# A transformer layer with two feed-forward blocks: gate/up weight loads requested by ScalarE instead of SyncE

**Profile.** The page is one execution under the profiler, slowest core; times in us unless marked ns, Lnnn a source line. Parts: engine busy times, 40 slices in busy tenths (PEclk is TensorE's granted clock), DMA queues, the critical chain, the costliest instruction groups (busy, mean ns, idle before and its releaser), DMA issues. The chain is left out here.

```text
span 2615.1 us, 33425 instructions
## 1 busy us (share of the span) xinstructions
PE 2574.4 (98%) x12792; PEld 2123.6 (81%) x12792; DVE 1591.8 (61%) x2312; ACT 763.1 (29%) x1132; POOL 864.6 (33%) x906
## 2 busy tenths in 40 slices
PE   7999999999999999999999999999999999999999
PEld 6888888888888887888788887888788878877887
DVE  6554445544554564564644645776877687676667
ACT  4333333333333231222212212222322332232222
POOL 1344344444444313323333233222222322222223
PEclk9999999999999999999999999999999999999999
DMA  4133333545444437768688687785577558645654
GB/s 167 65 128 118 130 131 112 129 120 137 120 117 128 121 141 274 253 223 322 224 293 277 220 316 228 270 269 193 193 279 259 191 193 289 243 166 221 233 197 137
DMA packets 286027, 511.95 MB, mean 196 GB/s; under 512 B 132944, under 2 KB 181200, under 8 KB 272080
## 3 DMA queue, kind: packets, MB, share of 16 engines
q1 hardware_dynamic: 285904, 510.35, 57.7%
HBM read 406.73 MB, written 103.55 MB: 195 GB/s over the span
## 5 line engine op out<-in xcount | busy, mean ns | idle before, releaser
L423 PE MATMUL ps<-XCh,WU 128*128 128x512 f32 x1512 | 592.0, 392 | 12.7 <-DVE p L1336 6.3
L424 PE MATMUL ps<-XCl,WU 128*128 128x512 f32 x1512 | 589.7, 390 | 0.0
L425 PE MATMUL ps<-XCh,WU 128*128 128x512 f32 x1512 | 589.4, 390 | 0.0
L738 POOL TENSOR_TENSOR hh<-C 128x512 f32<-128x512 f32 x108 | 150.6, 1395 | 824.9 <-ACT C L928 824.9
L729 POOL TENSOR_TENSOR UTl<-hh,UTh 128x512 fp32r<-128x512 f32 x216 | 285.9, 1346 | 320.2 <-ACT UTh L893 320.2
L423 PEld LDWEIGHTS ps<-XCh,WU 128*128 128x128 f32 x1512 | 284.5, 188 | 79.2 <-DVE p L1336 7.6
L423 PE MATMUL ps<-WD,UTh 128*128 128x512 f32 x864 | 338.4, 392 | 10.1 <-DVE res L1262 4.6
L424 PE MATMUL ps<-WD,UTh 128*128 128x512 f32 x864 | 337.0, 390 | 0.0
L425 PE MATMUL ps<-WD,UTl 128*128 128x512 f32 x864 | 336.9, 390 | 0.0
L425 PEld LDWEIGHTS ps<-XCh,WU 128*128 128x128 f32 x1512 | 284.6, 188 | 59.6
L424 PEld LDWEIGHTS ps<-XCl,WU 128*128 128x128 f32 x1512 | 284.6, 188 | 58.8
(11 more groups left out here) (143 smaller groups left out, 3758.0 us busy)
## 6 DMA issues: line engine op xcount, KB each, us to landing
WU<-wu_dram SPq DMA_DIRECT2D x108, 1792.0 KB, 7.3
WD<-wd_dram SPq DMA_DIRECT2D x216, 512.0 KB, 5.5
xT_dram<-stage SPq DMA_DIRECT2D x56, 256.0 KB, 4.3
stage<-xT_dram SPq DMA_DIRECT2D x56, 256.0 KB, 7.3
xt<-L_attn_hidden_states SPq DMA_DIRECT2D x32, 256.0 KB, 2.6
x_dram<-rc SPq DMA_DIRECT2D x32, 256.0 KB, 2.0
wu_dram<-stage SPq DMA_DIRECT2D x64, 128.0 KB, 2.2
wu_dram<-bl SPq DMA_DIRECT2D x64, 128.0 KB, 2.1
```

The costliest lines, as they stand in the source:

```text
L423: pe.matmul(dst, lh, rh, start=start, stop=False, skip_group_check=True)
L424: pe.matmul(dst, lh, rl, start=False, stop=False, skip_group_check=True)
L425: return pe.matmul(dst, ll, rh, start=False, stop=stop, skip_group_check=True)
L738: pool.tensor_tensor(hh[:, s % 2, u, 1], C21[:], C22[:], ALU.mult).then_inc(hh2_ok, 1)
```

**Old kernel.**

- time, median of 3 (range): 2620.3 us (2619.66 to 2621.29)
- profiled execution: time, span: 2616.93 us, 2615.1 us
- TensorE matmul busy: 2574.4 us, 98%
- VectorE busy: 1591.8 us, 61%
- GpSimd busy: 864.6 us, 33%
- ScalarE busy: 763.1 us, 29%
- `WU` loads: 108 of 1792 KB, all by SyncE's queue
- granted TensorE clock: 0.998 of full speed

**Reference program.**

```python
x = hidden_states                                   # (4, 1024, 512) float32
x = x + attn_ref(layernorm(x), ...)                 # retention and a gated MLP, both with residuals
x = x + ffn_ref(layernorm(x), w_gate, w_up, w_down)

# attn_ref(x): h = rmsnorm(x); q, k (8 heads of 64, with rope), v, g (8 heads of 128)
#   o = chunk_retention(q, k, v);  h = (rmsnorm(o) * silu(g)) @ o_w;  residual = h + x
#   gate, y = split(rmsnorm(residual) @ gate_w)     # inner size 1408
#   return residual + (silu(gate) * y) @ down_w
# ffn_ref(x): h = silu(x @ w_gate) * (x @ w_up)      # inner size 2048
#   of each 4 neighbours of h the 2 largest in magnitude are kept
#   return h_sparse @ w_down
```

**Patch.** The request for a unit's `WU` load moves from SyncE's program into ScalarE's, between the silu of the first gate sums and the silu of the second, for n from 0 to 105; the wait for the unit's seventh product moves with it. The first two `WU` loads stay with SyncE, as do all other transfers. In the last unit of a macro the request stands after ScalarE's `turned_round(macro + 1, 0)` and the hidden rounds of `early`. SyncE no longer waits for the unit's seventh product.

```diff
+        def load_up(eng, n):
+            eng.dma_start(WU[:, n % 2].rearrange("p a c j n -> p (a c j n)").bitcast(F32),
+                          wu_dram[weights_at(n)].rearrange("p a c j n -> p (a c j n)")).then_inc(wu_in[n % 2], 16)
@@ SyncE
-            def load_up(n):
-                sp.dma_start(WU[:, n % 2].rearrange("p a c j n -> p (a c j n)").bitcast(F32),
-                             wu_dram[weights_at(n)].rearrange("p a c j n -> p (a c j n)")).then_inc(wu_in[n % 2], 16)
@@
-            load_up(0)
-            load_up(1)
+            load_up(sp, 0)
+            load_up(sp, 1)
@@
-                if n + 2 < UNITS:
-                    sp.wait_ge(prod_ps, 7 * n + 7)
-                    load_up(n + 2)
                 after = downs_after(n)
@@ ScalarE
                 act.activation(sg1[:], ps[:, UA], ACT.Silu).then_inc(sg1_ok, 1)
                 last = n + 1 in MACRO_FIRST and n + 1 < UNITS
                 if last:
                     early, late = downs_between(macro)
                     turned_round(macro + 1, 0)
                     for k in early:
                         hidden_round(k)
+                if n + 2 < UNITS:
+                    act.wait_ge(prod_ps, 7 * n + 7)
+                    load_up(act, n + 2)
                 act.wait_ge(sum_ok, 5 * n + 5)
                 act.activation(C21[:], C21[:], ACT.Silu).then_inc(sg2_ok, 1)
```

**Predicted.** TensorE was taken to bound phases 2 and 3, busy 98% of the span. Of its 4.2 us waiting for gate/up loads, half to three quarters, about 2.5 us, would return: 2617.8 us, range 2614.8 to 2622.0.

**Outcome.** Run time stayed within half a per cent, down by 0.24%.

| | before | after |
|---|---|---|
| time, median of 11 runs (range) | 2619.7 us (2618.49 to 2621.29) | 2613.79 us (2611.34 to 2616.13) |
| profiled execution: time, span | 2616.93 us, 2615.1 us | 2613.44 us, 2611.6 us |

The ratio is 0.9976, 95% interval 0.9968 to 0.9985: the changed kernel is 5.9 us (0.24%) faster, and the interval runs from 3.9 to 8.4 us, which excludes zero and takes in 0.2% (5.2 us).

The account below looks back on a forecast made before the run.

Parts of the forecast that it names:

- where the time lay: First units of phase 2: only TensorE's waits for a gate/up load can be recovered, 4.2 us in two waits.
- the price of a wait: TensorE's two waits in the first units of phase 2: half to three quarters of 4.2 us back, about 2.5 us.
- sharing taken as equal: Early phase 2: gate/up loads in their own queue start at once, but share the 16 engines with the same bytes.
- nothing gained later: Later units have down products between them and loads with room to spare, so nothing is removed there.
- ScalarE's issue: Each unit: about 0.32 us, 35 us in all, fitting in ScalarE's wait for VectorE's sum, 4 us each.
- the slower way: Early loads land in about 14.6 us against 9.5 of room, down weights late at macro ends: about 2630 us; slower 0.07.
- the 15 us forecast for its 1 MB `xr` load: SyncE, no longer waiting for the unit, asks for the 1 MB xr load some 15 us earlier, into the same crowd.

**Why the prediction was wrong.**

**The main cause.** A unit is one set of seven products from one gate/up load. In the first units of phase 2, which have no down products between them (9.5 us a unit), the loads of units 3 and 6 landed 11.0 and 11.1 us after their issue because other transfers stood ahead of them in the one queue, and TensorE waited 1.6 and 2.6 us for them. The change let them land in 9.1 and 8.0 us, and asked for the second about 1 us earlier in its unit. With ScalarE asking for only those first eight loads the kernel took 2614.95 us against 2620.71, 5.8 us faster, nearly the whole 5.9 us of the change; with ScalarE asking for all the others and SyncE for these, it took 2620.44 us, no difference. That the order is enough, without a second queue or more throughput, is shown by the trace of a kernel that kept one queue and put the 1 MB loads behind these two gate/up loads: its first eight units gained 5.94 us, those of the change 5.64. As a whole that kernel was 4.1 us faster; it had also moved down loads ahead of gate/up loads at the four macro ends of phase 2 (where the next 1024 tokens begin), and one of these ends lost 1.98 us.

**Right: where the time lay.** The prediction said that only the waits of TensorE for a gate/up load could be recovered, 4.2 us in two waits in the first units. They fell to 0.4 us.

**Wrong: the price of a wait.** This is the term that failed. The prediction took the 4.2 us of idle time for all that could be won and counted half to three quarters of it, about 2.5 us. In fact 3.8 of 4.2 us went, and a wait cost more than its idle time: unit 6 had waited 2.6 us and gained 4.12. After that wait the granted clock was 0.57 from 1021 to 1025 us, a stretch mostly at the lower of TensorE's two levels (1.2 of 2.4 GHz), and 9 matmuls started where the changed kernel, at 1.00, started 19. At 0.43 us from one start to the next instead of 0.23, these nine cost about 1.7 us (an estimate); with the 3.8 us of waits that makes 5.5. The first eight units gained 5.64 us, more than twice the predicted sum. The Trainium skill (TensorE: Matmul & The Clock Gate, Part 1) says that the clock is halved or whole by how busy the engine has lately been; this trace agrees, with a clock of 0.57 behind a stand of 2.6 us. Behind the other wait, of 1.6 us, the granted clock stayed at 1.00.

**Wrong: sharing taken as equal.** The prediction let the load share the transfer engines with the same bytes and so keep part of its lateness. What happened at unit 6 is an exchange: the gate/up load landed in 8.0 us instead of 11.1, the 1 MB half load in 11.1 instead of 8.0. The prediction did not ask who waits for the other one: only VectorE, 0.7 us, off the path. At unit 3 sharing did cost something, as predicted: 9.1 us beside other loads, where the same load took 7.1 and 7.3 us in two kernels that kept one queue and put the residual loads behind it. But TensorE did not wait for it in either case, and unit 3 gained 1.86 us in both. The Trainium skill (DMA: Bandwidth & Descriptors, Issuing engines are not separate DMA queues) says that transfers asked for by different engines run on the same 16 engines and interleave, and that issuing from several saves only the time of the issue. The trace agrees that no throughput was won, with a median landing of 7.4 us after 7.3. That only the time of the issue is saved is not what was measured here: by the 5.64 us in the first units, a second queue is also worth whatever a load no longer stands behind.

**Doubtful: nothing gained later.** The prediction saw no gain in later units. The two traces have 1.80 us at and around the four macro ends of phase 2, where the request now comes from ScalarE after its hidden rounds: at the first end 2.8 us after the first down load instead of 2.7 us ahead of it. With all but the first eight loads asked for by ScalarE these ends gained 1.0 us in the trace and nothing that the times can show (interval 2.6 us faster to 2.1 us slower), so this part is read from traces and not confirmed. Its cause stays open too: the waits listed for TensorE at the first end are 0.8 us before and 1.1 us after.

**Right: ScalarE's issue, and the slower way.** The 0.33 us of each request stood in ScalarE's wait for VectorE, which was 400.2 us before and 398.2 us after. The feared doubling of the landing of the early loads to 14.6 us did not come: the slowest of the first eight that ScalarE asked for took 9.8 us, the slowest of all 12.0. (By its own terms that fear comes to more than the 2630 us given for it: 5.1 us in three or four units, less the 4.2 us waited before, is 2631 to 2637.) SyncE ran ahead by more than the 15 us forecast for its 1 MB `xr` load, by 21 us, and that did cost unit 2 its 0.69 us: its load, asked for behind three `WD`, two `res` and the `xr` load instead of ahead of them, landed in 9.8 us instead of 7.5. With SyncE held back by its old wait the loss was gone and the kernel took 2613.25 us.

**What to carry to other kernels.**

Look for a wait on a load in the stretch where the kernel has the least work per load, and read from the timeline what stands ahead of that load in its queue and who waits for that, and when; putting the load ahead of bytes that have slack is the gain, whether by a second queue or, as one trace here shows, by order in the one. Price a wait of TensorE with what follows it: look at the granted clock in the microseconds behind it. When a transfer is moved back, check the whole chain behind it: four stores that moved along with the 1 MB load turned a 2.6 us wait for weights into a 2.9 us wait for VectorE.

**What the runs showed that was not expected.**

The same wait of TensorE, 2.1 us for VectorE at two macro starts of phase 3, was followed by a clock of 0.91 over 20 us in the trace after and by 1.00 in the trace before, which made 1.6 us of difference each time. The moved requests are not what made it: the kernel in which ScalarE asks for only the first eight loads leaves the loads of phase 3 with SyncE, and its trace has the same clock of 0.91 at the first of the two places and both losses, 1.62 and 1.59 us. So two traces here can differ by over 3 us at places that the change does not bear on; the trace of before happened to have fewer of these stretches, and by its span alone the change would have looked like 3.5 us instead of the timed 5.9.
